# Two loads for the first weights in place of four, and another order around tile 3

### What is the reference?

```python
res = x
inv = rsqrt(bn_var + 1e-5)
h = (x - bn_mean) * (bn_gamma * inv) + bn_beta
X = rfft2(h, norm='ortho')
Y = X * (alpha_real + 1j * alpha_imag)
h = irfft2(Y, s=(80, 80), norm='ortho')
res2 = h
t = conv1x1(h, pi_w, pi_b)                              # 256 -> 256
y = gelu(dwconv3(t, dw_w, dw_b), approximate=False)     # 3x3 depthwise
y = conv1x1(y, fpw_w, fpw_b)                            # 256 -> 256
y = gelu(conv1x1(y, ffn1_w, ffn1_b), approximate=False) # 256 -> 512
y = conv1x1(y, ffn2_w, ffn2_b)                          # 512 -> 256
h = conv1x1(y, po_w, po_b) + res2
out = conv1x1(h, post_w, post_b) + res
```

### Which lines change?

The raw first weights come in two loads, of 4096 bytes a row (all of fpw and the first half of ffn1) and of 2048 bytes a row (the second half of ffn1), in place of four of 1024 or 2048 bytes a row; make_w1(0) waits for the first and make_w1(1) for the second. TensorE runs make_b_out behind w2 of tile 0 and not ahead of z of tile 3, and VectorE's take_b_out moves likewise. VectorE takes res2 and the low part of tile 3 ahead of the split of post, res2 of tile 4 ahead of the first taps of tile 2, and the low part of tile 5 later. ScalarE takes the affine of tile 4 behind t1 of tile 2.

```diff
             def load_raw1():
 
-                in_fpw, in_ffn1 = views(raw_w1, [(KC, C), (KC, E2)])
-                for q in range(KC):
-                    sp.dma_start(r_ffn1[:, q, :], in_ffn1[:, q, :]).then_inc(raw1_loaded[q], 16)
-                    sp.dma_start(r_fpw[:, q, :], in_fpw[:, q, :]).then_inc(raw1_loaded[q], 16)
+                first = KC * C + E2
+                sp.dma_start(raw1[:, 0:first], raw_w1[:, 0:first]).then_inc(raw1_loaded[0], 16)
+                sp.dma_start(raw1[:, first:], raw_w1[:, first:]).then_inc(raw1_loaded[1], 16)
...
# t1_stage
-                if t == 2:
+                if t == 4:
                     pe.wait_ge(b_out_taken, 1)
# make_b_out
-                wait_for(pe, t1_taken, 1, 2 * KC, 2)
+                wait_for(pe, t1_taken, 3, 2 * KC, 2)
# make_w1
-                pe.wait_ge(raw1_loaded[q], 32)
+                pe.wait_ge(raw1_loaded[q], 16)
# TensorE's list
             make_w2(1)
-            make_b_out()
             z_stage(3, 0, 1)
...
             w2_stage(0)
+            make_b_out()
             z_stage(5)
# ScalarE's list
             affine(3)
-            affine(4)
             gelu2(0, 1)
             res_high(3)
             take_t1(2)
+            affine(4)
             take_t1(3)
# VectorE's list
             split_g1(0)
-            take_b_out()
             split_w2(0)
             res_low(2)
             split_w2(1)
             taps(1, 0, 2)
+            res2(3)
+            taps(1, 2, 3)
+            res_low(3)
             split_post()
-            taps(1, 2, 3)
-            res2(3)
-            taps(1, 3, 4)
-            res_low(3)
-            taps(1, 4, 5)
+            taps(1, 3, 5)
             split_g2(0, 0)
-            taps(1, 5, 7)
+            taps(1, 5, 6)
             split_g2(0, 1)
-            taps(1, 7, 8)
+            taps(1, 6, 8)
+            res2(4)
             taps(2, 0, 1)
-            res2(4)
             split_g1(1)
+            take_b_out()
             res2(5)
             taps(2, 1, 3)
             res_low(4)
-            res_low(5)
             taps(2, 3, 6)
...
             split_g1(2)
+            res_low(5)
             taps(3, 1, 8)
             split_g2(2, 0)
-            res2(6)
             taps(4, 0, 1)
             split_g2(2, 1)
+            res2(6)
+            taps(4, 1, 2)
             res_low(6)
-            taps(4, 1, 3)
+            taps(4, 2, 3)
             split_g1(3)
```

### What did one profiled run look like?

One profiled execution on the slowest core, in us unless ns is written; L12 is line 12 of the kernel. 1 busy time (PEld: TensorE's weight loads), 2 busy tenths in 40 slices (PEclk: granted clock), 3 DMA queues, 4 the chain that ended last, 5 costly groups with the idle time before them and its releaser, 6 DMA issues.

```text
span 258.3 us, 3624 instructions; the slowest of 8 cores (257.6 to 258.3 us)
## 1 busy us (share of the span) xinstructions
PE 251.8 (97%) x1298; PEld 220.4 (85%) x1298; DVE 221.7 (86%) x342; ACT 177.1 (69%) x265; POOL 16.1 (6%) x21
## 2 busy tenths in 40 slices
PE   7989998999999999999999999999999999999995
PEld 5778998898888988988888889888888888888895
DVE  2559999999899999999799799897996999978332
ACT  4477799869658687696585876975857585656450
POOL 1000000002100101001001001010010010101000
PEclk9999999999999999999999999999999999999999
DMA  5999654113675352560743604206024052254521
GB/s 116 290 316 292 226 157 144 26 71 41 139 148 161 61 170 82 102 210 4 155 154 57 192 6 79 76 0 152 3 38 114 0 80 76 39 129 100 140 103 51
DMA packets 14520, 29.07 MB, mean 113 GB/s; under 512 B 1167, under 2 KB 12295, under 8 KB 14375
## 3 DMA queue, kind: packets, MB, share of 16 engines
q1 hardware_dynamic: 10960, 22.97, 29.1%
q0 software_dynamic: 3264, 5.74, 14.5%
q10 hardware_dynamic: 279, 0.14, 0.2%
HBM read 22.29 MB, written 6.55 MB: 112 GB/s over the span
## 4 chain that ended last, share of the span: by engine, by line
PE 81%; DVE 9%; DMA 4%; issue 3%; ACT 1%; SPq 1%; DVEq 0%; ACTq 0%
PE out_ps L335 39%; PE f_ps L335 26%; PE t_ps L335 10%; PE z_ps L358 7%; DVE acc_sb L837 6%; DMA xw_sb<-in_xw 4%; DVE res_l L809 1%; DVE x_sb L800 1%; DVE w_l L822 0%; ACT acc_sb L600 0%; SPq L284 0%; DVE g_l L844 0%; SPq L283 0%; ACT g_h L603 0%; ACT res_h L573 0%
## 5 line engine op out<-in xcount | busy, mean ns | idle before, releaser
L837 DVE SCALAR_TENSOR_TENSOR acc_sb<-t_sb,vecs,acc_sb 128x480 f32<-128x480 f32 (+1 forms) x224 | 139.7, 689 | 0.0
L616 ACT ACTIVATE g_sb<-f_ps,b 128x480 f32<-128x480 f32 (+1 forms) x56 | 35.7, 638 | 37.3 <-PE f_ps L335 37.2
L851 DVE TENSOR_TENSOR g_l<-g_sb,g_h 128x960 fp32r<-128x960 f32 (+1 forms) x28 | 31.1, 1109 | 17.1 <-ACT g_h L620 17.1
L335 PE MATMUL f_ps<-g_h,w_h 128*128 128x480 f32 (+1 forms) x112 | 42.3, 377 | 0.0
L335 PE MATMUL f_ps<-g_h,w_l 128*128 128x480 f32 (+1 forms) x112 | 41.4, 370 | 0.0
L335 PE MATMUL out_ps<-g_l,w_h 128*128 128x480 f32 (+1 forms) x112 | 41.4, 369 | 0.0
L335 PE MATMUL out_ps<-g_h,w_l 128*128 128x480 f32 (+1 forms) x112 | 41.3, 369 | 0.0
L335 PE MATMUL f_ps<-g_l,w_h 128*128 128x480 f32 (+1 forms) x112 | 41.3, 369 | 0.0
L335 PE MATMUL out_ps<-g_h,w_h 128*128 128x480 f32 (+1 forms) x112 | 41.2, 368 | 0.1
L358 PEld LDWEIGHTS z_ps<-toep_sb,xw_sb 120*128 120x128 f32 (+1 forms) x224 | 27.1, 192 | 2.6 <-DMA xw_sb<-in_xw 1.0
L358 PE MATMUL z_ps<-toep_sb,xw_sb 120*128 120x120 f32 (+1 forms) x224 | 27.8, 276 | 1.0 <-DMA xw_sb<-in_xw 0.7
(11 more groups left out here) (83 smaller groups left out, 350.6 us busy)
## 6 DMA issues: line engine op xcount, KB each, us to landing
xw_sb<-in_xw SPq DMA_DIRECT2D x12, 512.0 KB, 6.6
x_sb<-in_x SPq DMA_DIRECT2D x12, 480.0 KB, 7.1
out<-xres_sb SPq DMA_DIRECT2D x12, 480.0 KB, 3.1
xres_sb<-in_x POOLq DMA_DIRECT2D x11, 480.0 KB, 6.2
t_sb<-in_raw_w SPq DMA_DIRECT2D x1, 1024.0 KB, 13.8
xw_sb<-in_xw SPq DMA_DIRECT2D x2, 320.0 KB, 5.8
x_sb<-in_x SPq DMA_DIRECT2D x2, 320.0 KB, 6.9
g_sb<-in_raw_w SPq DMA_DIRECT2D x2, 256.0 KB, 4.6
```

The lines of the kernel that those rows point to most:

```text
L335: ins = mm(dst, stat[i][a], mov[i][b], start=(first and i == 0 and p == 0), stop=(last and i == n - 1 and p == len(PASSES) - 1))
L616: activation(g2_sb[:, c, 0:npx(t)], f1_ps[c % 2][:, 0:npx(t)], ACT.Gelu, bias=b1[:, c:c + 1]).then_inc(gelu2_done, 1)
L837: stt(a, t1_rows(tiles, k, dh, dw), tap_w(dh, dw, k), a, ALU.mult, ALU.add) \
L851: tt(g2_l[:, two, 0:npx(t)], g2_sb[:, two, 0:npx(t)], g2_h[:, two, 0:npx(t)].bitcast(f32), ALU.subtract).then_inc(g2_l_done, 1)
```

### What were the times without the change?

| | |
|---|---|
| time, median of 3 runs | 260.31 us (259.98 to 260.59) |
| the profiled execution: time, span of its slowest core | 260.08 us, 258.3 us |
| spans of the 8 cores | 257.6 to 258.3 us |
| TensorE matmuls busy | 251.8 us (97%) |
| VectorE busy | 221.7 us (86%) |
| ScalarE busy | 177.1 us (69%) |
| chain that ended last | TensorE 81%, VectorE 9%, DMA 4% |
| granted TensorE clock | 0.999 to 1.0 of full on every core |

### Did it help?

The kernel now needs 2.4% more time.

The changed kernel takes 266.34 us (median of 8 runs, 266.07 to 266.88) against 260.07 us (259.83 to 260.59, 8 runs) before: a ratio of 1.0243, 95% interval 1.023 to 1.0255. It is slower by 6.3 us. The profiled execution took 266.41 us; its slowest core has a span of 264.6 us.

What follows compares the result with a forecast made beforehand. TensorE, busy for 97% of the span and almost without a break from 50 us, was taken to set the end. Order 0.3 us plus loads 0.3 us gave 0.6 us saved, 259.7 us; range 259.0 to 260.6.

Steps and rivals of the forecast that it cites:

- From 50 us on TensorE is busy almost without a break and sets the end: TensorE after 50 us: the change counts only where it moves the moment from which TensorE runs without waiting.
- needs 512 KB in place of 384, some 0.4 us more: First w1 product: a larger first load at 310 GB/s, with TensorE still ahead of the second xw block at 13.98.
- The prediction's way to the other side: First load straddles the DMA gap, lands at 6.2 us, later work starts 0.4 to 0.8 us later: 260.6 us; slower 0.15.
- Two issues fewer bring later blocks 0.3 us sooner: Loads at the start: second xw block expected 0.3 us earlier, and VectorE's chain with it.
- The order around tile 3 brings 0.3 us: Before 50 us: z of tile 5 done by about 49, w1 of tile 1 waits for g_l alone, at 49.65 not 49.99.

### Why was the prediction wrong?

The forecast was 259.7 us, 0.6 us faster; it is 266.3 us, 6.3 us slower. **The main cause of the slowdown is one move in VectorE's list: the residual of tile 6 was put behind a tap pair and a low part of g.** That makes it 2.33 us late, ScalarE's copy of t1 of tile 5 behind it just as late, and TensorE waits 2.36 us for a free bank ahead of t1 of tile 6 on every core; on five of eight cores the granted clock then falls to 0.50 for some 3.4 us, which costs 1.5 us more. Putting this move alone back in the changed kernel took it from 266.3 to 263.3 us. Making it alone in the kernel before took that from 260.0 to 261.5 us, with a wait of 1.7 us and the clock held in seven of eight runs. The second cause is the first load of 512 KB: with four loads put back the changed kernel took 263.9 us. With both put back it took 260.9 us, so the two add. The last 0.9 us came from the low part of tile 5, which VectorE did later.

Point by point:

- *"From 50 us on TensorE is busy almost without a break and sets the end", so that only what comes before 50 us counts.* This is the step that failed. It was true of the kernel before, and was carried to the changed one though the diff also reorders VectorE between 50 and 90 us. A TensorE that never waits says that its inputs come in time, not by how much. The slack could be read in the kernel before: ScalarE had waited 1.19 us for that residual, its first pair of copies of t1 of tile 5 was done at 82.8 us (82.06 + 0.74), and TensorE asked for the bank at 83.65. That is 0.85 us of slack against a delay of 2.33 us, or 1.5 us of wait by this sum. The runs showed 1.7 us with the move alone, and 2.36 us in the changed kernel.
- *The clock was not in the sum.* It was 0.999 to 1.0 on every core before. Behind the wait of 2.36 us it fell to the level of 1.2 GHz on five cores of eight, which cost them 1.5 us, and the time is that of the slowest core. The Trainium skill, in "TensorE: Matmul & The Clock Gate", Part 1, says that the gate follows how busy the array has lately been, by a window that runs free of the kernel; the trace agrees in that the same wait on the same program cost some cores the clock and others not.
- *The first product "needs 512 KB in place of 384, some 0.4 us more".* Right in kind, and mis-sized. It also put no wait of TensorE and no slower matmuls on the late load. On four cores the first w1 matmuls began at 6.17 to 6.60 us and not near 4.9, and on two of these the four of them took 3.78 us, against 1.88 to 2.70 before. Core 2's w1 of tile 1 began 2.06 us later than on the slowest core of before, with the gain of the new order already in it. The forecast counted bytes at 310 GB/s. Core 2 reached 103 to 249 GB/s between 2 and 6 us, with 747 KB moved by 6 us, yet the first 512 KB were whole only about 6.5 us (5.8 us behind their issue at 0.7). The prediction's way to the other side, a first load that lands at 6.2 us, was this case; it put 0.4 to 0.8 us on it, and four loads in its place gave back 2.4 us. With two loads of 384 KB each, seven cores of eight began at 4.9 us, and over ten runs the median was that of four loads.
- *Two issues fewer bring later blocks 0.3 us sooner.* Right only for the cores that got their weights in time: with the 512 KB load kept and the residual of tile 6 put back those had spans of 257.9 to 258.2 us, and with four loads put back too all cores had 258.4 to 259.0 us. The slowest core decides, and in the profiled execution it was not one of these.
- *The order around tile 3 brings 0.3 us.* Its mechanism was right: with four loads and the residual of tile 6 put back, w1 of tile 1 began at 49.26 us on average over the cores, and 49.53 before (z of tile 5 at 47.75 and 1.78 us more). It began 0.10 us after VectorE's g_l ended and TensorE had idled 0.67 us. With the low part of tile 5 put back too, so that only this part of the change is left, the time is 0.9992 of before (0.9964 to 1.0021), which neither shows nor excludes 0.3 us.
- *Not looked at: the low part of tile 5.* Moved behind the low part of g of tile 2, it left VectorE idle for 1.7 us in front (0.8 us before) and added 1.07 us behind, which cost 0.93 us of TensorE's waits once the larger wait was gone. With it put back too, those waits were gone and the kernel came down from 1.0034 to 0.9992 of before.

What stays open is why the first 512 KB are whole by 4.7 us on some cores and by 6.5 us on others in the same run. Which cores are late changes from run to run. A late core came with less in the first load too, only more rarely: in five of twelve runs with four loads and in two of ten with 384 KB, both on the second chip. The Trainium skill, in "DMA: Bandwidth & Descriptors", "Why a DMA increments its semaphore by 16 and not by 1", says that one DMA is spread over up to 16 engines that finish independently; that would fit the 747 KB moved while the first 512 KB are not whole, but no row here shows single engines.

### What carries over to other kernels?

Read every line of a reordering, also where the bottleneck engine shows no wait: for each item that moves later, take the engine next in line, find how long it waited for that item and when its own product was asked for, and compare this slack with the durations that now stand in front. A wait of TensorE can cost more than its length, since its clock may fall behind it (here 1.5 us on top of 2.36), and with eight cores the unlucky one sets the time. Joining loads saves issues, but keep in the first load what the first consumer needs and nothing else: here two loads of the right 384 KB took the time of four, and two with 512 KB first cost 2.4 us.

### What did the runs show of the hardware?

In the profiles, the fall of the clock goes with the length of TensorE's idle time ahead: behind 0.7 to 0.8 us, at t1 of tile 3, no core of eight fell (the kernel before), behind 1.7 us none of eight, behind 2.36 us five of eight in the changed kernel and five in that with four loads. Over all runs on the first chip, the core spans with a mean clock of 0.993 or less are none of 104 in the kernel before, 1 of 64 with the wait of 1.7 us, and 21 of 32 with that of 2.36 us and four loads. The length is not the whole account: on the second chip 6 of 168 core spans of the kernel before were as low, and no trace of those runs tells where the clock fell.

At the start the granted clock of the record does not tell all. On core 2 after, four matmuls of 512 columns took 3.78 us with a granted clock of 1.00 in the stretch:

```profile
6.60:8.50 1.90, 1.90 (x3) 1.00 0.87 221
```

The same four took 1.98 us on core 0, which had idled 1.07 us, and on core 6, which had idled 1.44 us. By their durations core 2 ran at half the rate. How long the idle time was does not alone decide this either: with the residual of tile 6 put back and the 512 KB load kept, three cores idled 0.82 to 1.07 us and took 3.78 us, and one idled 2.06 us and took 2.56. Cores that had not idled took from 1.88 to 3.13 us over all profiles.
